# Mixture of experts: all tokens through all experts, or listed rows in tiles behind the last batch

**Profile.** One profiled execution on the slowest core, in us unless ns is written; L12 is line 12 of the kernel. 1 busy time (PEld: TensorE's weight loads), 2 busy tenths in 40 slices (PEclk: granted clock), 3 DMA queues, 4 the chain that ended last, 5 costly groups with the idle time before them and its releaser, 6 DMA issues.

```text
span 1253.1 us, 29470 instructions
## 1 busy us (share of the span) xinstructions
PE 1098.7 (88%) x10317; PEld 735.0 (59%) x10317; DVE 830.4 (66%) x1974; ACT 602.3 (48%) x1700; POOL 364.6 (29%) x289
## 2 busy tenths in 40 slices
PE   2768999989966999999977799998997689999898
PEld 2435666765633567666554366776664347667655
DVE  6775657665677576676666757657677666676657
ACT  2523655553352455556235256556425435556542
POOL 2453253200035614510003463250003334514000
PEclk7878999999986999999998799999998879999999
DMA  8600000001200000000110000000021000000002
GB/s 132 129 1 10 2 2 2 2 2 40 73 1 0 10 2 2 2 2 6 56 53 2 9 2 2 2 2 2 10 68 37 1 9 2 2 2 2 2 25 61
DMA packets 45307, 24.02 MB, mean 19 GB/s; under 512 B 20704, under 2 KB 43560, under 8 KB 45136
## 3 DMA queue, kind: packets, MB, share of 16 engines
q1 hardware_dynamic: 40880, 20.31, 7.1%
q10 hardware_dynamic: 4272, 1.70, 0.5%
HBM read 20.93 MB, written 1.40 MB: 18 GB/s over the span
## 4 chain that ended last, share of the span: by engine, by line
PE 51%; issue 31%; DVE 12%; POOL 2%; DMA 2%; ACT 1%; DVEq 0%; SPq 0%; POOLq 0%; ACTq 0%
PE bank L1217 39%; PE bank L1264 9%; DVE probT L708 2%; DVE arena L910 2%; DMA bias<-ext_dram 1%; PE bank L1327 1%; DVE nmax L778 1%; POOL qy L567 1%; POOL og L558 1%; POOL og L560 1%; DVE og L734 0%; DVE rs L624 0%; PE bank L1321 0%; DVE rs L623 0%; DVE p L964 0%
## 5 line engine op out<-in xcount | busy, mean ns | idle before, releaser
L1098 ACT ACTIVATE prob<-bank,nmax 128x128 f32<-128x128 f32 (+3 forms) x512 | 263.2, 528 | 103.4 <-DVE nmax L778 63.8
L1217 PE MATMUL bank<-arena 32*128 32x384 f32 (+3 forms) x3328 | 267.5, 459 | 27.9 <-DVE arena L910 25.4
L778 DVE TENSOR_REDUCE nmax<-bank 128x1 f32<-128x128 f32 (+2 forms) x384 | 172.2, 505 | 130.3 <-PE bank L1217 130.0
L1217 PEld LDWEIGHTS bank<-arena 32*128 32x128 f32 x3328 | 153.3, 191 | 114.7 <-issue 45.4
L1264 PE MATMUL bank<-cst,prob 128*128 128x128 f32 x1280 | 175.7, 278 | 15.0 <-ACT prob L1098 10.2
L1054 ACT ACTIVATE probT<-bank 128x512 f32<-128x512 f32 x176 | 101.8, 599 | 149.0 <-PE bank L1264 149.0
L1264 PEld LDWEIGHTS bank<-cst,prob 128*128 128x128 f32 x1280 | 142.9, 142 | 46.2 <-ACT prob L1098 32.6
L558 POOL TENSOR_TENSOR og<-og 128x512 f32<-128x512 f32 x16 | 20.3, 1268 | 432.9 <-DVE og L734 279.0
L1217 PE MATMUL bank<-xnT,wexp 128*128 128x512 f32 x256 | 115.2, 592 | 0.0
L708 DVE COPY probT<-bank 128x512 f32<-128x512 f32 x144 | 95.8, 684 | 18.0 <-PE bank L1264 18.0
L1098 ACT ACTIVATION_READ_ACCUMULATOR prob<-bank,nmax 128x1 f32 x512 | 105.4, 206 | 0.0
(11 more groups left out here) (270 smaller groups left out, 1718.7 us busy)
## 6 DMA issues: line engine op xcount, KB each, us to landing
wexp<-L_ffn_kernel_gating_EDF SPq DMA_DIRECT2D x32, 128.0 KB, 2.3
wexp<-L_ffn_kernel_up_EDF SPq DMA_DIRECT2D x32, 128.0 KB, 2.2
wexp<-L_ffn_kernel_down_EFD SPq DMA_DIRECT2D x32, 128.0 KB, 2.2
bias<-ext_dram SPq DMA_DIRECT2D x8, 256.0 KB, 10.8
xs<-x_next ACTq DMA_DIRECT2D x4, 256.0 KB, 2.7
out<-x SPq DMA_DIRECT2D x4, 256.0 KB, 3.8
wwink<-L_attn_w_wink SPq DMA_DIRECT2D x3, 256.0 KB, 4.7
wselk<-L_attn_w_selk SPq DMA_DIRECT2D x3, 256.0 KB, 4.6
```

Of the source, the lines that this page charges most:

```text
L778: ins = dve.tensor_reduce(nmax[:, r, k:k + 1], bank[r][:, c0:c0 + w], AX_X, ALU.max, negate=True)
L1098: ins = act.activation(prob[:, r, c0:c0 + w], bank[r][:, c0:c0 + w], ACT.Exp, bias=nmax[:, r, k:k + 1], accum_out=sums[:, g % 2, a, q, r:r ...
L1217: return pe.matmul(out, l, r, start=start, stop=stop, skip_group_check=True)
```

**Old kernel.**

| | us |
|---|---|
| median of 3 runs | 1253.39 (1250.27 to 1256.86) |
| the profiled execution, its own time | 1254.82 |
| its span in the trace | 1253.1 |
| TensorE busy, matmul | 1098.7 (88%) |
| VectorE busy | 830.4 (66%) |
| ScalarE busy | 602.3 (48%) |
| GpSimd busy | 364.6 (29%) |

**Reference program.**

```python
xn = layernorm(x)
x = x + L0_attn(xn) + L0_ffn(xn)          # silu attention of 8 heads; FFN of 352, weights and inputs in blockwise FP4
xn = layernorm(x)
x = x + L1_attn(xn) + L1_ffn(xn)

# L1_attn: 16 heads, three attentions (low rank, 32 selected tokens, full keys), mixed by a gate
#   k_nope = rms(xn @ w_ckv) @ w_dk_nope   # 32 latent values;  v1 = rms(xn @ w_ckv) @ w_dv
#   ... return out @ w_proj

def L1_ffn(x):                             # E = 8 experts, D = 128, F = 256
    probs = softmax(x @ router_DE)
    weights, indices = top_k(probs, 2)
    norm_weights = softmax(weights)
    full_weights = sum(one_hot(indices, 8) * norm_weights[..., None], axis=2)
    gating = einsum('BTD,EDF->BTEF', x, gating_EDF)
    fuse = silu(gating) * einsum('BTD,EDF->BTEF', x, up_EDF)
    down = einsum('BTEF,EFD->BTED', fuse, down_EFD)
    return einsum('BTED,BTE->BTD', down, full_weights)
```

**Patch.** In each batch the router's two choices become rows in DRAM: a row holds the normed token, its weight and the place of its result. Positions in the expert lists come from a prefix sum by matmul (`POS`), and GpSimd stores the rows by indirect DMA, 8 of 128 rows for each batch. Behind the last batch a plan is computed, and 39 tiles of 128 rows of one expert each are loaded, turned, sent through gate, up, silu, down, weighted and stored to `results` by indirect DMA; at the end both results of each token are read back and added to `x1`, which is kept in DRAM for each batch. All experts' weights are loaded once into `wall`, which shares its memory with the bias of the first layer. The front work of the next batch moves into the last three attention groups, the last group's projection into the next batch's first layer (`project_tail`, `add_tail`). `keep_busy` adds 13 matmuls of 512 columns for each batch whose product is overwritten, and the key and value projections of the low-rank attention run over 128 rows, 96 of them zero, in place of 32.

```diff
+TOP = 2
+TOKENS = B * S
+TILES = TOKENS * TOP // P + E - 1
+ROW = D + 2
+LISTS = E * TOKENS + E * P
+SLOTS, OUTS = 8, 6
...
-    "pe": {(0, 0): [("S", "SELT"), ("T0", "KQ"), ("T1", "KS")], (0, 3): [("T0", "VS")]},
+    "pe": {(0, 0): [("S", "SELT"), ("T0", "KQ"), ("T1", "KS")], (0, 3): [("T0", "VS")],
+           (3, 2): [("S", "POS")], (3, 3): [("PV", "XN")]},
     "dve": {(0, 0): [("M1", "cSELT"), ("M3", "cKQ"), ("C0", "gate")], (0, 3): [("C0", "cVS")],
-            (1, 0): [("C0", "R5")], (2, 0): [("C0", "R9 R10")], (3, 0): [("C0", "R14")], (3, 1): [("M3", "R15")],
-            (3, 2): [("M3", "R17")], (3, 3): [("C0", "R18")]},
-    "act": {(0, 0): [("E3", "cKS")], (1, 1): [("C1", "pexp")], (2, 1): [("C1", "wexp")]},
-    "pool": {(0, 0): [("", "ropeS")]},
+            (1, 0): [("C0", "R5 F3")], (2, 0): [("C0", "R9 R10 F8 F11 F12")], (3, 0): [("C0", "R14 R15")], (3, 1): [("M3", "R17 R18 F13")],
+            (3, 2): [("M3", "cPOS F14 F15")], (3, 3): [("C0", "F16 F17")], (3, 4): [("C3", "F18 F19")]},
+    "act": {(0, 0): [("E3", "cKS")], (1, 1): [("C1", "pexp")], (2, 1): [("C1", "wexp")], (3, 0): [("E3", "rows0 rows1")],
+            (3, 3): [("C1", "cXN")]},
+    "pool": {(0, 0): [("", "ropeS")], (3, 2): [("", "lists")]},
...
-    "pe": "PV- REP1 REP0 AV2- PROJ XN XQ",
-    "dve": "rec mREP1 mREP0 cAV2- cPROJ",
-    "act": "cf cPV- cXN cXQ",
+    "pe": "PV- XQ REP1 REP0 AV2-",
+    "dve": "rec mREP1 mREP0 cAV2-",
+    "act": "cf cPV- cXQ",
...
+        lists = nc.dram_tensor("lists", [LISTS, ROW], F32, kind="Internal").ap()
+        results = nc.dram_tensor("results", [TOP * TOKENS + TILES * P, D], F32, kind="Internal").ap()
+        x1_all = nc.dram_tensor("x1_all", [B + 1, P, TT * D], F32, kind="Internal").ap()
...
+            sp.wait_ge(s["pool_init"], 10)
+            for n in range(LISTS // (8 * P)):
+                sp.dma_start(lists[n * 8 * P:(n + 1) * 8 * P, :].rearrange("(p j) n -> p (j n)", p=P),
+                             rows[:, :, :, :].rearrange("p k t n -> p (k t n)")).then_inc(s["lists_clear"], 16)
...
+                sp.wait_ge(s["x1_done"], b + 1)
+                sp.dma_start(x1_all[bass.ds(b, 1)].rearrange("a p n -> p (a n)"), x1[:, :, :].rearrange("p t n -> p (t n)")).then_inc(s["x1_stored"], 16)
...
+            for e in range(E):
+                for j, w in enumerate(("gating_EDF", "up_EDF")):
+                    sp.dma_start(wall[:, e, j], t["L1_ffn_kernel_" + w][e].rearrange("d (f n) -> d f n", f=2)).then_inc(s["wall_in"], 16)
+                sp.dma_start(wall[:, e, 2], t["L1_ffn_kernel_down_EFD"][e].rearrange("(f p) n -> p f n", p=P)).then_inc(s["wall_in"], 16)
...
+            def tile_load(i):
+                if i >= SLOTS:
+                    sp.wait_ge(s[f"y_out{(i - SLOTS) % OUTS}"], 16 * ((i - SLOTS) // OUTS + 1))
+                first = sp.value_load(plan[0:1, 0, i:i + 1], min_val=0, max_val=LISTS - P)
+                sp.dma_start(tile_row[:, i % SLOTS, :], lists[bass.ds(first, P), :]).then_inc(s[f"tile_in{i % SLOTS}"], 16)
...
+            for j in range(OUTS):
+                sp.wait_ge(s[f"y_out{j}"], 16 * len(range(j, TILES, OUTS)))
+            of = results[0:TOP * TOKENS, :].rearrange("(k p b n) d -> p k b (n d)", k=TOP, p=P, b=B)
+            for b in range(B):
+                for k in range(TOP):
+                    sp.dma_start(outcome[:, k, b, :], of[:, k, b, :]).then_inc(s[f"sum_in{b}"], 16)
...
+                sp.dma_start(t["out"][b].rearrange("(t p) d -> p t d", p=P), total[:, b, :].rearrange("p (t d) -> p t d", t=TT)).then_inc(s[f"out_done{b}"], 16)
...
+                for k in range(TOP):
+                    for tt in range(TT):
+                        pool.indirect_dma_start(lists[:, :], bass.IndirectOffsetOnAxis(slot[:, k, tt:tt + 1], 0), rows[:, k, tt, :], None).then_inc(s["lists_done"], 16)
...
+            for i in range(TILES):
+                pool.wait_ge(s["at_ready"], i + 1)
+                pool.wait_ge(s["y_ready"], i + 1)
+                pool.indirect_dma_start(results[:, :], bass.IndirectOffsetOnAxis(result_at[:, i:i + 1], 0), tile_y[:, i % OUTS, :], None).then_inc(s[f"y_out{i % OUTS}"], 16)
...
+                elif kind == "cPOS":
+                    st.link(dve.tensor_tensor(place[:, :, :], ps[:, 0:TT * E].rearrange("p (t e) -> p t e", t=TT), list_at[:, :, :], ALU.add))
+                    st.link(dve.tensor_tensor(places[:, :, :, :].rearrange("p k t e -> p k (t e)"), chosen[:, :, :, :].rearrange("p k t e -> p k (t e)"),
+                                              bc(place[:, :, :].rearrange("p (a t) e -> p a (t e)", a=1), [P, TOP, TT * E]), ALU.mult))
+                    st.link(dve.tensor_reduce(slot_f[:, :, :], places[:, :, :, :], AX_X, ALU.add))
+                    dve.tensor_copy(slot[:, :, :], slot_f[:, :, :]).then_inc(s["slots_ready"], 1)
...
+                def add_tail(b):
+                    dve.wait_ge(s["tail_ready"], b + 1)
+                    dve.tensor_tensor(x1[:, :, :], b4[3], x1[:, :, :], ALU.add).then_inc(s["x1_done"], 1)
...
+            pl = Steps(dve, s["dve_end"], 0)
...
+            def turned_rows(i):
+                dve.wait_ge(s["turned_in"], i + 2)
+                if i >= 2:
+                    dve.wait_ge(s["eg_ready"], i - 1)
+                dve.tensor_copy(tile_xT[:, i % 2, :], bank[i % 2][:, 0:P]).then_inc(s["xt_ready"], 1)
+                dve.wait_ge(s[f"tile_in{i % SLOTS}"], 16 * (i // SLOTS + 1))
+                dve.scalar_tensor_tensor(result_at[:, i:i + 1], tile_row[:, i % SLOTS, D + 1:ROW].bitcast(I32), used[:, i:i + 1], spare[:, i:i + 1],
+                                         ALU.mult, ALU.add).then_inc(s["at_ready"], 1)
...
+                dve.tensor_tensor(fuse[:, i % 2, :], esg[:, i % 2, :], bank[4 + i % 2][:, 2 * P:4 * P], ALU.mult).then_inc(s["fuse_ready"], 1)
+                if i + 2 < TILES:
+                    turned_rows(i + 2)
...
+                pl.link(dve.tensor_tensor(total[:, b, :], total[:, b, :], outcome[:, 0, b, :], ALU.add))
+                dve.tensor_tensor(total[:, b, :], total[:, b, :], outcome[:, 1, b, :], ALU.add).then_inc(s["sum_ready"], 1)
...
+                    elif kind in ("rows0", "rows1"):
+                        act.wait_ge(s["lists_clear"], LISTS_CLEAR)
+                        act.wait_ge(s["rows_free"], FIRST + b)
+                        act.activation(rows[:, int(kind[4]), :, 0:D], xn[:, :, :], ACT.Copy).then_inc(s["rows_ready"], 1)
...
+            def turned_fuse(i):
+                act.wait_ge(s["ht_turned"], i + 1)
+                if i >= 2:
+                    act.wait_ge(s["dn_ready"], i - 1)
+                act.activation(fuseT[:, i % 2].rearrange("p f n -> p (f n)"), bank[2 + i % 2][:, 0:2 * P], ACT.Copy).then_inc(s["ht_ready"], 1)
+            def weighted(i):
+                act.wait_ge(s["dn_ready"], i + 1)
+                if i >= OUTS:
+                    act.wait_ge(s[f"y_out{i % OUTS}"], 16 * (i // OUTS))
+                act.activation(tile_y[:, i % OUTS, :], bank[6 + i % 2][:, 0:D], ACT.Copy, scale=tile_row[:, i % SLOTS, D:D + 1]).then_inc(s["y_ready"], 1)
+            for i in range(TILES):
+                act.wait_ge(s["eg_ready"], i + 1)
+                if i >= 2:
+                    act.wait_ge(s["fuse_ready"], i - 1)
+                act.activation(esg[:, i % 2, :], bank[4 + i % 2][:, 0:2 * P], ACT.Silu).then_inc(s["esg_done"], 1)
+                if i >= 1:
+                    turned_fuse(i - 1)
+                if i >= 2:
+                    weighted(i - 2)
...
-                    ins = mm(ps[:, :], flat(wk_nope[:, heads, :]), cT[QL:P, :])
+                    ins = mm(ps[:, :], flat(wk_nope[:, heads, :]), cT[:, :])
...
+            def keep_busy(n, times):
+                for _ in range(times):
+                    mm(bank[n][:, :], ident, cosT[:, :])
...
+            def project_tail(b):
+                pe.wait_ge(s["wproj_in"], 16)
+                pe.wait_ge(s["og_ready"], FIRST + b * NG)
+                for tt in range(TT):
+                    ins = mm(bank[3][:, tt * P:(tt + 1) * P], og[:, 0, tt * P:(tt + 1) * P], wproj[:, NG - 1, :])
+                ins.then_inc(s["tail_ready"], 1)
...
+                keep_busy(7, 5)
...
+                keep_busy(3, 5)
...
+                keep_busy(3, 3)
...
-                for e in range(1, E):
-                    down(e - 1, 1 - e % 2)
-                    if e < E - 1:
-                        gate_up(e + 1, 1 - e % 2)
-                    if e == 4:
-                        fills(last[5], b)
-                fills(last[6], b)
-                down(E - 1, 1)
...
+            def turn_rows(i):
+                pe.wait_ge(s[f"tile_in{i % SLOTS}"], 16 * (i // SLOTS + 1))
+                if i >= 2:
+                    pe.wait_ge(s["xt_ready"], i - 1)
+                pe.transpose(bank[i % 2][:, 0:P], tile_row[:, i % SLOTS, 0:D], ident).then_inc(s["turned_in"], 1)
+            def gate_up(i):
```

(191 more changed lines are left out.)

173 lines of the change are left out of this document (120 added, 53 removed).

**Estimate beforehand.** The prediction took TensorE to set the pace in the expert stage, where the change acts hardest. Its terms summed as 1253 - 178 + 8 + 143 - 8 + 6 = 1224 us, range 1170 to 1268.

**Effect.** New time over old: 0.9747, so faster.

The changed kernel takes 1216.47 us (median of 4 runs, 1215.12 to 1230.65) against 1251.93 us for the kernel before in the same comparison: a ratio of 0.9747, 95% interval 0.9716 to 0.9778 (the quotient of the two medians is 0.972). The slowest of the four runs had a mean granted clock of 0.898, the others 0.942 to 0.951. The profiled execution's span is 1213.4 us, 39.7 us less than before.

What follows compares the result with a forecast made beforehand.

Steps and rivals of the forecast that it cites:

- TensorE bounds the expert stage; 178 us leave, and 8 us of hidden work come into the open: Expert stage: TensorE busy 44.00 of 46.00 us; four batches lose 178 us, hidden work puts back 2 us each, 8 us.
- A tile takes 2.8 us, through handovers between four engines and a lower clock: 39 tiles behind the last batch: estimated 2.8 us each, 109 us, with register reads and small matmuls between engines.
- The bare sum of TensorE work: Per tile: 0.90 us gate and up, 0.49 us down, three transposes of 0.15 us; together 1.84 us, 72 us for all.
- The plan and first loads 10 us, the end 24 us: Around the tiles: plan and first loads 10 us; end reads 2 MB, writes 1 MB at 132 GB/s, about 24 us.
- 143: Behind the last batch: tiles 109 us, plan and first loads 10 us, end about 24 us, together 143 us.
- The matmuls without a reader give back 8 us: In the stretch with clock 0.66: matmuls without a reader may give back 2 us a batch, 8 us.
- Work moved into the attention costs 6 us, since VectorE has room: Attention: front work, positions and row copies moved there cost about 6 us, since VectorE has room.
- what came into the open: Batches: repeated weights, the projection and the next batch's start, hidden by the experts, put back 2 us each, 8 us.
- The direction: Whole kernel: faster by over 0.5% with chance 0.72, within 0.5% 0.10, slower 0.18.
- the main term: Expert stage: eight experts are 44.4 us of TensorE work a batch; 178 us leave the four batches.

**Why the time fell, and where the prediction was right or wrong.**

The main cause is that the experts' dense work left the batches: TensorE had been busy for 44 of 46 us with them in every batch, and 39 tiles behind the last batch, 69 us at 1.82 us each, replace 178 us of it. From the last scores of a batch to the next batch it was 56.1 us and is 15.5 us, three times over (-121.9 us); behind the last batch 58.4 us became 120.0 (+61.6). That is 60 us less in all, and 20 us of it are given back: attention +18.6, start and first layer +11.6, norms -9.6. The rearranged schedule put into the kernel before by itself, with dense experts, made it slower, 1265.7 against 1252.5 us. Only the moved last projection and the projections over 128 rows were not in that run.

The prediction was 1224 us, in a range of 1170 to 1268, and 1216.5 was measured. Its steps, one by one:

- "TensorE bounds the expert stage; 178 us leave, and 8 us of hidden work come into the open": right. The batches lost 121.9 us, and the last one 44 us up to the plan (58.4 less the 14 us in which its attention ends), 166 in place of 170.
- "A tile takes 2.8 us, through handovers between four engines and a lower clock": this step failed. A tile took 1.82 us, and the clock was 1.00. The bare sum of TensorE work that stood in front of it, 1.84 us, was the better estimate, though in part by luck: 1.82 us is 1.64 us of TensorE's own work and 0.18 us of gaps. The tile loop works on several tiles at once: gate and up of a tile are issued ahead of the down of the tile before, so ScalarE, VectorE and GpSimd work in TensorE's shadow. With 384 columns more in each tile, TensorE ran without a gap at 2.28 us a tile, 0.64 of it extra, so 1.64 us is its own share. With 12 row slots in place of 8 the kernel took 1208.3 us and a tile 1.71 us: 0.11 of the 0.18 us had been loads that wait for the store eight tiles back, 3.52 us for a store and 1.98 us for the load behind it in one gap of the chain.
- On that store the Trainium skill, "DMA: Bandwidth & Descriptors", section "Anatomy of one DMA — SWDGE (gpsimd) path", gives about 2.0 us of fixed cost, most of it the wait for the write's receipt. The last of the 39 stores of 64 KB, alone at the end, took 2.22 us, which agrees; the two in the chain amid the tiles took 3.52 and 3.53 us, which the fixed cost alone does not explain. They are long ones: with half of the gate and up matmul left out, the 26 stores whose landing is on record took 2.22 to 3.90 us, with a median of 2.25.
- "The plan and first loads 10 us, the end 24 us": measured 19 us (from the last copies of the attention, 1107.5, to the first store, 1126.2) and 18 us. With the tiles that is 106 us in place of 143.
- "The matmuls without a reader give back 8 us": right. The norms and first projections lost 9.6 us, their first two stretches at clock 1.00 instead of 0.66 and 0.87; without these matmuls the changed kernel took 1224.4 us, 8 us more, and the clock there was 0.68 and 0.84.
- "Work moved into the attention costs 6 us, since VectorE has room": wrong in size, it cost 18.6 us. The room is an average. In the window below the front's eleven operations on 4 values a partition need 2.2 us and lie ahead of the maxima of the scores, which begin 2.44 us after the scores' last group of matmuls has begun (749.72), in place of 0.32 us (814.88 before). The next scores came 1.37 us later, and in the other three batches 1.38 or 1.39. In the kernel before with the front moved and no lists the four attentions were 10.8 us longer; the remaining 8 us came with the lists. The largest part of them is the positions in the lists: TensorE waits 1.66 us for the last of their five small operations, in each batch, and the scores behind come at least 1.28 us later than without the lists.
- Not in the prediction: the start. The 17 transfers that clear the lists take their queue 20.4 us to issue, and the store that the first `x1` waits for stood behind them. VectorE waited 6.86 us; with that store ahead the wait was gone and the kernel took 1206.3 us, 10 us less, of which the wait accounts for 7. Another 3.1 us lie ahead of the first layer; no run looked into them.

So of the 37 us by which the tiles, plan and end were overestimated, 29 were paid out elsewhere: 13 us in the attention, 12 us at the start, 4 us in what came into the open. The direction and the main term were right; that the total came within 8 us is luck, because two errors met.

VectorE in the changed kernel, batch three, where the front's operations (L770 to L776) stand between the router's (L942) and the maxima (L900); start, us, engine:

```profile
749.09 0.16 DVE L942 TENSOR_TENSOR tw<-top 128x4 f32<-128x4 f32 x1
749.19 0.17 DVE L770 TENSOR_SCALAR rs<-rs 128x4 int32<-128x4 int32 x1
...
751.18 0.16 DVE L776 SCALAR_TENSOR_TENSOR rs<-rs 128x4 f32<-128x4 f32 x1
751.56 0.69 DVE L849 TENSOR_TENSOR og<-qm,bank 128x512 f32<-128x512 f32 x1 [0.22 <-ACT probT L1230]
752.16 1.41 DVE L900 TENSOR_REDUCE nmax<-bank 128x1 f32<-128x384 f32 x4
```

In the kernel before the same stretch goes from the router to the weighting without a break:

```profile
814.25 0.17 DVE L820 TENSOR_TENSOR tw<-top 128x4 f32<-128x4 f32 x1
814.45 0.69 DVE L734 TENSOR_TENSOR og<-qm,bank 128x512 f32<-128x512 f32 x1
815.20 1.42 DVE L778 TENSOR_REDUCE nmax<-bank 128x1 f32<-128x384 f32 x4
```

The positions in the changed kernel, batch three: the last of VectorE's five operations (start, us, engine), and TensorE's matmuls behind it, with the wait in brackets:

```profile
813.77 0.14 DVE L871 COPY pause<-cst 128x1 f32<-128x1 f32 x1
...
814.04 1.09 PE L1459 MATMUL bank<-cst,prob 128*128 128x128 f32 x8 [1.66 <-DVE pause L871]
```

What stays open: how the remaining 8 us divide exactly. The positions' wait is read from the trace, and no run left them, ScalarE's row copies or the stores of the lists out one by one. How the three gains beyond the change (the store ahead and more slots, which were run, and less front in the attention, which was not) add up was not tried either.

**What to carry to other kernels.**

Where a stage is bound by TensorE and most of its products are thrown away, here those of six experts in eight, listing the rows can pay even with a plan, indirect stores and a second pass over DRAM; price the tile loop by TensorE's own sum if several tiles are in work at once, and look at the ring of buffers for what comes on top. "The engine has room" is no price for work laid into a stage with a short chain: ask which wait it stands in front of. And bulk transfers with no hurry, issued ahead of a small one that someone waits for, can delay it by the time that their queue needs to issue them, 20.4 us here.

**What the runs showed of the hardware that was not expected.**

- GpSimd is busy 0.96 us for an indirect store of 128 rows (954 to 982 ns over the 39 stores of the tiles, rows of 512 bytes; a median of 959 ns for the 32 with rows of 520 bytes, the longest 1.48 us).
- A matmul of 384 f32 columns held TensorE for 0.64 us where its gaps were filled, yet 37 of them, 24 us of TensorE, cost only 12 us of kernel time (by the traces 14.7 us from the first store to the last): part of it went into gaps. 256 columns less in each of 39 tiles, an estimated 17 us by the 0.43 us for each, gave only 5.8 us; why so little is not shown.
- Issuing a transfer of 520 KB from SBUF to DRAM occupied its queue for 1.2 us (median of 17), against 0.33 to 0.72 us for a store of `x1`, 256 KB. Size alone does not set it: in the same queue, ahead of the clears, loads of 256 KB took 0.34 to 2.47 us to issue, and one of 0.5 KB took 6.70. How much of that is waiting for room in the queue the trace does not show.
